# A k column sent through device memory and back to all partitions, instead of broadcast by TensorE transposes

### What does this kernel compute?

```python
# layer 0, for each graph (adjacency of 0 and 1, the diagonal set)
feat_proj = feats @ fc_w.T + fc_b
q = feat_proj @ q_w.T + q_b                      # one number a node
k = feat_proj @ k_w.T + k_b                      # one number a node
logits = q + swapaxes(k, 2, 1)                   # row i, column j: q[i] + k[j]
masked = logits + (1.0 - adj_mat) * -1e9
masked = where(masked >= 0, masked, 0.01 * masked)
x = softmax(masked, axis=-1) @ feat_proj + feats
# layer 1, 8 heads of 32
q, k, v = (x @ W.T + b for Wq, Wk, Wv)
logits = einsum(q, k) / sqrt(32) + log(clip(adj, 1e-8, None))
out = softmax(logits) @ v @ Wo.T + bo
return layer_norm(x + out) * gamma + beta
```

### Which lines change?

For groups 4 to 31 TensorE's transposes are gone. VectorE transposes the k column in blocks of 32 by 32 (`turn_k`), which leaves rows of 32 values in `k_turned`; four DMAs write these to a small tensor in device memory, and one DMA reads it back, broadcast over all 128 partitions, into `k_rows`. ScalarE adds q, graph by graph and in place; VectorE adds the bias and the mask for all four graphs in one instruction. Groups 0 to 3 keep the old way.

```diff
 BANK_USES = [
-    [("kb", 2), ("Q1", 4), ("fp0", 1), ("fp1", 1), ("fp3", 1), ("AG0", 2), ("K1", 3)],
+    [("Q1", 4), ("fp0", 1), ("fp1", 1), ("fp3", 1), ("AG0", 2), ("K1", 3)],
     [("Q0", 4), ("AG1", 3), ("V0", 4), ("fp2", 1), ("ET", 2), ("V1", 4), ("K0", 3)],
 ]
+WHERE["kb"] = (0, None, None)
+SPREAD_FROM = 4
...
+            def keep_k(u):                                    # SyncE
+                sp.wait_ge(k_ready, u.n - SPREAD_FROM + 1)
+                at_least(sp, k_spread, 16 * (u.n - SPREAD_FROM))
+                for r in range(R):
+                    q = slice(r * DK, (r + 1) * DK)
+                    sp.dma_start(k_kept_rows[:, q], k_turned[r * DK:r * DK + G, :]).then_inc(k_kept, 16)
+
+            def spread_k(u):
+                sp.wait_ge(k_kept, 16 * R * (u.n - SPREAD_FROM + 1))
+                sp.wait_ge(drained["kb"], u.n)
+                sp.dma_start(k_rows[:, :, :], k_kept_rows.partition_broadcast(P)).then_inc(k_spread, 16)
...
                 if lives(t - 3, 1):
                     load_adjT(Group(t - 3))
+                if lives(t - 1, 2):
+                    keep_k(Group(t - 1))
+                    spread_k(Group(t - 1))
                 if lives(t - 5):
                     store(Group(t - 5), 0)
...
             def iteration(t):                                 # TensorE
-                if lives(t - 2, 2):
-                    broadcast_k(Group(t - 2))
                 if lives(t - 6):
                     project_out(Group(t - 6), 1)
...
+            def add_q(u):                                     # ScalarE
+                act.wait_ge(k_spread, 16 * (u.n - SPREAD_FROM + 1))
+                for g in range(G):
+                    last = fn(k_rows[:, g, :], k_rows[:, g, :], ACT.Identity, bias=fp[u.parity][:, g, D:D + 1])
+                last.then_inc(k_plus_q_ready, 1)
...
                     copy_k(Group(t - 3), 1)
+                if lives(t - 1, 2):
+                    add_q(Group(t - 1))
+                if lives(t - 3):
                     copy_k(Group(t - 3), 0)
...
+            def turn_k(u):                                    # VectorE
+                for g in range(G):
+                    dve.wait_ge(drained[f"fp{g}"], u.n + 1)
+                at_least(dve, k_kept, 16 * R * (u.n - SPREAD_FROM))
+                v.transpose(k_turned[:, :].rearrange("p (e g) -> p e g", g=G),
+                            fp[u.parity][:, :, D + 1:D + 2].rearrange("p g o -> p o g").to_broadcast([P, DK // G, G])).then_inc(k_ready, 1)
+
             def make_logits(u):
+                if u.n >= SPREAD_FROM:
+                    dve.wait_ge(mask_ready, u.n + 1)
+                    dve.wait_ge(k_plus_q_ready, u.n - SPREAD_FROM + 1)
+                    has_drained(v.scalar_tensor_tensor(logit[:, :, :], k_rows[:, :, :], logit_bias[:, 0:1], mask[:, :, :],
+                                                       ALU.add, ALU.add), "kb")
+                    return
...
                     clip_adj(Group(t - 4))
+                if lives(t - 1, 2):
+                    turn_k(Group(t - 1))
                 if lives(t - 2, 1):
                     make_x1T(Group(t - 2), 0)
```

More of the change, by code:

```diff
@@ L68, in exists, with gat_then_attention @@
         return 0 <= self.n < T
-def gat_then_attention(nc, xT, adj, adjT, fc_w, fc_wT, vectors, qk_b, wT, row_vectors, out):
+def gat_then_attention(nc, xT, adj, adjT, fc_w, fc_wT, vectors, qk_b, wT, row_vectors, k_kept_rows, out):
     with ExitStack() as ctx:
@@ L111, in gat_then_attention @@
         adj_in, adjT_in = sb("adj_in", G, N), sb("adjT_in", G, N)
+        k_turned, k_rows = sb("k_turned", DK), sb("k_rows", G, N)
         mask, adj_clip = sb("mask", G, N), sb("adj_clip", G, N)
@@ L156, in gat_then_attention @@
         adj_loaded, adjT_loaded = sem("adj_loaded"), sem("adjT_loaded")
+        k_ready, k_kept, k_spread = sem("k_ready"), sem("k_kept"), sem("k_spread")
+        k_plus_q_ready = sem("k_plus_q_ready")
         filled = {name: sem(f"filled_{name}") for name in WHERE}
@@ L212, in before @@
                 other, other_lag = BANK_USES[b][place]
-                if 0 <= t - other_lag < T and not (other == "kb" and t - other_lag < 2):
+                if 0 <= t - other_lag < T:
                     if (other, t - other_lag) in LEADING_USES[b]:
@@ L286, in enter @@
                 load_adj(Group(5))
+                keep_k(Group(4))
+                spread_k(Group(4))
                 store(Group(0), 0)
@@ L851, in enter @@
                 copy_attenT(Group(3))
+                add_q(Group(4))
                 copy_k(Group(2), 0)
@@ L1184, in enter @@
                 lower_OT(Group(0), 1)
+                turn_k(Group(4))
                 make_x1T(Group(3), 0)
@@ L1545 @@
     out = nc.dram_tensor("out", (B, N, D), F32, kind="ExternalOutput").ap()
-    gat_then_attention(nc, *args, out)
+    k_kept_rows = nc.dram_tensor("k_kept_rows", (G, N), F32, kind="Internal").ap()
+    gat_then_attention(nc, *args, k_kept_rows, out)
     r = run_bass_kernel_spmd(nc, [arrays], core_ids=[0])
```

### Where does the old version spend its time?

How to read it: one execution, slowest core, us unless ns; L and a number is a source line. 1 busy time by engine, 2 the same in 40 slices (tenths; PEclk the granted TensorE clock), 3 DMA queues, 4 the chain that set the end, 5 groups by cost and what they waited for, 6 DMA issues and landing times.

```text
span 911.1 us, 33403 instructions
## 1 busy us (share of the span) xinstructions
PE 886.0 (97%) x14250; PEld 797.1 (87%) x14250; DVE 691.6 (76%) x1397; ACT 609.8 (67%) x1321; POOL 686.1 (75%) x546
## 2 busy tenths in 40 slices
PE   9899999999999999999999999999999999999975
PEld 7788999989999888999998999999899999897865
DVE  3568778878777867877887877787787778777676
ACT  4565777666677666677766667767667776666543
POOL 2367877787977778887778797777888777867764
PEclk9999999999999999999999999999999999999999
DMA  5102222211221121122122122212112221111011
GB/s 196 48 25 71 72 60 60 60 56 53 71 72 60 49 71 48 60 73 60 60 60 60 48 72 72 60 48 71 49 60 72 60 71 49 37 37 36 26 37 36
DMA packets 33411, 54.32 MB, mean 60 GB/s; under 512 B 2928, under 2 KB 20848, under 8 KB 33264
## 3 DMA queue, kind: packets, MB, share of 16 engines
q1 hardware_dynamic: 33264, 52.19, 18.6%
HBM read 35.40 MB, written 16.78 MB: 57 GB/s over the span
## 4 chain that ended last, share of the span: by engine, by line
PE 92%; DVE 4%; ACT 2%; issue 1%; POOL 1%; DVEq 0%; ACTq 0%
PE f_ps L338 39%; PE a_ps L514 9%; PE s_ps L436 7%; PE a_ps L482 7%; PE f_ps L395 6%; PE s_ps L455 6%; PE o_ps L490 6%; PE s_ps L449 3%; PE a_ps L507 3%; PE f_ps L385 1%; PE f_ps L378 1%; DVE neg_max L1067 1%; PE s_ps L357 1%; PE s_ps L442 1%; ACT probs L766 1%
## 5 line engine op out<-in xcount | busy, mean ns | idle before, releaser
L1381 POOL TENSOR_TENSOR probs<-probs,adj_clip 128x512 f32<-128x512 f32 x252 | 335.5, 1348 | 98.7 <-ACT probs L766 98.3
L1067 DVE TENSOR_REDUCE neg_max<-s_ps 128x4 f32<-128x512 f32 x256 | 163.5, 679 | 3.2 <-PE s_ps L436 3.2
L1060 DVE SCALAR_TENSOR_TENSOR x1T<-f_ps,cols,xT_in 128x512 f32<-128x512 f32 x64 | 48.1, 751 | 148.3 <-PE f_ps L395 148.0
L766 ACT ACTIVATE probs<-s_ps 128x512 f32<-128x512 f32 x256 | 132.6, 603 | 29.9 <-PE s_ps L455 26.9
L1393 POOL TENSOR_TENSOR out_gamma<-scaled,rows 128x512 f32<-128x512 f32 x63 | 84.5, 1341 | 25.4 <-DVE scaled L1134 25.4
L1095 DVE TENSOR_TENSOR OT_lo<-OT,OT_hi 128x512 fp32r<-128x512 f32 x64 | 87.4, 1366 | 2.0 <-ACT OT_hi L745 2.0
L1373 POOL TENSOR_TENSOR x1T_lo<-x1T,x1T_hi 128x512 fp32r<-128x512 f32 x62 | 77.8, 1272 | 12.6 <-ACT x1T_hi L734 12.6
L1367 POOL TENSOR_TENSOR atten<-exp,rinv 128x512 f32<-128x512 f32 x32 | 33.3, 1041 | 70.0 <-DVE rinv L1053 70.0
L1402 POOL TENSOR_TENSOR out_sb<-out_gamma,rows 128x512 f32<-128x512 f32 x63 | 82.1, 1303 | 0.2
L1362 POOL TENSOR_TENSOR xT_lo<-xT_in,xT_hi 128x512 fp32r<-128x512 f32 x62 | 79.0, 1294 | 4.1 <-ACT xT_hi L712 4.1
L780 ACT ACTIVATE log_var<-mean_var,eps_col 128x2 f32<-128x2 f32 x64 | 18.9, 296 | 94.4 <-DVE mean_var L1114 93.5
(11 more groups left out here) (133 smaller groups left out, 2628.4 us busy)
## 6 DMA issues: line engine op xcount, KB each, us to landing
xT_in<-in_xT SPq DMA_DIRECT2D x32, 512.0 KB, 3.6
out<-out_sb SPq DMA_DIRECT2D x63, 256.0 KB, 2.2
adj_in<-in_adj SPq DMA_DIRECT2D x32, 256.0 KB, 2.8
adjT_in<-in_adjT SPq DMA_DIRECT2D x32, 256.0 KB, 3.2
w_in<-in_wT SPq DMA_DIRECT2D x1, 1024.0 KB, 8.1
fcw_nat<-in_fc_w SPq DMA_DIRECT2D x1, 256.0 KB, 3.0
fcw_in<-in_fc_wT SPq DMA_DIRECT2D x1, 256.0 KB, 4.6
rows<-in_row_vectors SPq DMA_DIRECT2D x1, 256.0 KB, 9.7
```

Of the source, the lines that this page charges most:

```text
L766: fn(probs[p][:, r, :, :, :], s_ps[r][:, :], ACT.Exp).then_inc(exp_ready, 1)
L1067: v.tensor_reduce(neg_max[:, r, :], s_ps[r][:, :].rearrange("p (j n) -> p j n", j=S * C), AX_X, ALU.max, negate=True).then_inc(max_ready, 1)
L1381: g_.tensor_tensor(probs[p][:, r, :, :, :], probs[p][:, r, :, :, :], adj_clip[:, S * p:S * (p + 1), :].unsqueeze(2).to_broadcast([P, S, C, ...
```

### How long did it take before?

| | |
|---|---|
| median of 3 runs | 911.63 us (910.68 to 912.96) |
| the profiled execution's own time | 913.25 us |
| its span | 911.1 us |
| PE (TensorE matmul) busy | 886.0 us, 97% |
| DVE (VectorE) busy | 691.6 us, 76% |
| ACT (ScalarE) busy | 609.8 us, 67% |
| POOL (GpSimd) busy | 686.1 us, 75% |
| share of the last chain | PE 92%, DVE 4%, ACT 2% |
| mean granted TensorE clock | 0.998 |
| DMA engines busy, q1 | 18.6% of 16 engines |

### What was predicted before the run?

The prediction took TensorE as the bound: 28 x 0.44 = 12.3 us at most, which would give 899 us. Less a little for late DMAs and the start, it expected 10 us off: 902 us, range 898 to 914.

### Faster or slower?

About level: a run takes 0.42% less time than it did.

The changed kernel takes 908.76 us (904.63 to 910.38, 14 runs), the kernel before 911.60 us (910.68 to 913.33, 14 runs): the ratio is 0.9958, 95% interval 0.9949 to 0.9968. By this ratio, which goes by all the runs, it is faster by 0.42%, some 3.8 us; the medians are 2.8 us apart. 9.6 us were forecast, and 12.3 us are in the removed transposes.

What follows compares the result with a forecast made beforehand.

Steps and rivals of the forecast that it cites:

- What bounds the kernel, and what the change saves there: Whole kernel: TensorE, 97% busy, is the bound; removing its transposes in 28 groups wins at most 12.3 us.
- the four transposes of an iteration: TensorE's chain between the K products and the output projection: 0.44 us saved in each of 28 groups.
- the trip through device memory: Steady iteration: block transpose at 453.5, row back at 460.9, before the first K copy ends at 461.3 us.
- the small writes: DMAs of the k row to device memory: landing some 2.2 us after the issues end, at 457.7 us.
- The four adds: ScalarE, between its two K copies: at most 0.4 us each, ending at 462.9 us.
- The second K copy: ScalarE, behind the adds: 0.69 us, ending at 463.6, just ahead of the Q product at 463.8 us.
- The rival way to a slower kernel: Each iteration: DMAs 1.5 to 2 us longer, K drained 1 us late, about 927 us; chance of slower 0.18.
- some iterations with a late DMA: Steady part: an occasional late trip takes a little off the 12.3 us; no separate size given.
- the start, where the first trip (group 4) may wait: Pipeline start, group 4: a possible wait takes a little off the 12.3 us; no separate size given.

### Why the direction was right and the size wrong

**What bounds the kernel, and what the change saves there: right.** The prediction took TensorE as the bound and the four transposes of an iteration as 0.44 us of its chain, 12.3 us in 28 groups. The iterations went from 26.87 to 26.43 us. With the first of the 28 groups left on TensorE the kernel took 901.36 us against 912.43, a gain of 11.1 us where 27 x 0.44 = 11.9 are in the chain; with that and four transposes that nobody reads put back into each of the other 27 iterations it took 913.72 us.

**That the trip through device memory is in time in the steady part: right.** The prediction had the read back landing 7.4 us after the block transpose's start, before ScalarE's first K copy ends. In the trace it is 6.5 us (450.73 to about 457.2): the small writes landed 1.2 us after the last issue at group 4, where 2.2 had been taken from the 256 KB stores. The four adds take 1.27 us, not the 1.6 taken as a bound. The second K copy ends 0.8 us before the Q product that needs its bank. The rival way to a slower kernel, a trip late in every iteration, did not come about.

**What the first trip costs: wrong, and this is the main cause of the outcome.** The prediction gave "some iterations with a late DMA" and "the start, where the first trip (group 4) may wait" 2.3 us together (12.3 less 10), with no row for the start. The first trip alone costs 5.3 us in one trace of the changed kernel and 6.0 us in another, and leaving out that trip alone made the kernel 5.8 us faster (901.36 against 907.18 us, timed together). The trip was costed from a steady iteration, where the block transpose stands 10.45 us ahead of the Q product. At group 4 it stands behind other VectorE work that belongs to the fill of the pipeline and starts at 81.4 us; TensorE is through with what comes ahead of the Q product at 85.1. From 81.4 us to the end of the K copy at 89.0 are 7.7 us: transpose, four issues, write, read, four adds, copy. Only 3.8 of them are covered. ScalarE works its list in order, and its second K copy stands behind the adds. So the late row of k becomes a wait of TensorE for a PSUM bank that has nothing to do with it. VectorE stood 4.8 us for the row as well; a kernel with the K copy ahead of the adds was not run, so whether that order alone would have spared TensorE the wait is open.

**The clock behind the wait: not in the prediction's sum at all.** The wait is 3.95 us. In the first of two traces of the changed kernel the granted clock fell from 1.00 to a mean of 0.66 in the five microseconds from 90 us on, in the second to 0.50, and twelve Q matmuls and a transpose that take 2.89 us at full clock took 4.71 and 5.46 us. The budget of the first trace closes: 3.95 us of wait, less 0.44 for the transposes that this iteration no longer has, and 4.71 - 2.89 = 1.82 for the clock give 5.33 us, against 5.31 measured. With 3.6 us of matmuls that nobody reads put into the wait the clock stayed full and the stretch was 1.6 to 2.3 us shorter; that kernel took 903.66 us, ratio to before 0.9892, where the changed kernel had 0.9946 on another chip, a larger difference than the stretch explains. The Trainium skill, "TensorE: Matmul & The Clock Gate", section "HAM oscillation — how this bites in real kernels", describes matmuls that start cold because TensorE stood waiting for a DMA. By that rule a wait like this one costs more than its own length, and these traces agree: 3.95 us of wait came with 1.8 to 2.6 us of slower matmuls, though in the first of them the matmuls right behind the wait still ran at full clock.

**What the rest is, and what stays open.** The steady part saves 11.7 us of the chain, as measured in the kernel whose first trip is left out. The first trip takes 5.3 to 6.0 us of that. A further 1.1 us went in the drain of the pipeline, where the granted clock fell to a mean of 0.66 over five microseconds (865 to 870 us) and one step of small score matmuls took 2.56 us, against 1.45 in the trace of the kernel before. That leaves 4.6 to 5.3 us, and the ratios of the changed kernel in two sets of runs give 3.8 us (0.9958) and 4.9 us (0.9946). Of the 5.8 us between the 9.6 forecast and the 3.8 measured, 3.0 to 3.7 are thus the first trip (5.3 to 6.0 less the 2.3 allowed) and 1.1 the fall of the clock in the drain. Every trace of a changed kernel has such a fall near the end, and the one trace of the kernel before has none. Other executions of the kernel before had a mean granted clock down to 0.995 where the traced one had 0.998, so it is not shown that the change brings this fall about. The times of the changed kernel differ more among themselves (904.63 to 910.38) than those before (910.68 to 913.33), and the fall of the clock behind the first trip's wait, which came at another moment in the second trace, gives some 0.75 us of it. The first 60 us differ by up to 2.3 us between traces, and by 1.5 us between two kernels that do the same there, so this does not come from the change.

### What carries over to other kernels?

A detour with latency is judged where it has least cover, not in the steady iteration: walk its first use through the pipeline's fill, with the rows of that stretch, and leave the first groups on the old way as long as the cover is short. A wait put into an in-order engine's list is passed on to everything behind it, so ask which PSUM bank it holds. And where a TensorE must stand some microseconds, as it did here for 3.95, try matmuls that nobody reads in the wait: 3.6 us of them kept the clock full, and 6.70 us of them kept it full too but cost about what they won.

### What did the runs show that was not expected?

A write of 0.5 KB to device memory took 1.17 us in the chain, and four of them were issued in 1.3 us. The broadcast read of one 2 KB row into 128 partitions took 3.2 us (median of 28, 3.0 to 3.7), about what plain loads of as many bytes took (medians 2.8 and 3.4 us). The one VectorE instruction that replaced a q sum of 1.28 us and four adds of 0.34 us took 1.76 us (median of 28), but only 0.75 us at group 4, where GpSimd was idle meanwhile. `OT_lo`, another VectorE instruction that reads two tensors of 128x512 from SBUF, spreads in the same way before the change, from 0.68 to 1.81 us (median 1.15). That this is contention with GpSimd was not tried.
